# Score products of two attention layers: four 32-row products side by side in place of 128-row products against zero-padded keys

## The diff under test

`kz` and its DMA copies are gone. The two kinds of product become one step, `strips`: two score products of group g and two turned products of group g - 2 (`LEAD = 2`), each reading 32 rows of the stacked keys and queries; the four sit on four different groups of 32 rows and write four PSUM banks. A strip waits for what both of its halves need. Stacked queries and keys get four buffers each (three and two before), the maxima two, layer 1's gate results 13 slots (10 before). The planned times are new, and at most phases the number of expert chunks per group is uneven (`SPLIT`).

```diff
-SIL0, SIL1 = 6, 10
+SIL0, SIL1 = 6, 13
+STACKS = 4
+LEAD = 2
-LEN0, LEN1, GAP, LENT = 24.0, 34.8, 27.0, 22.0
+LEN0, LEN1, GAP, LENT = 23.28, 34.8, 27.0, 22.0
...
+SPLIT = [(4, 5, 4, 3), (10, 10, 9, 7)]
+def strips_at(g, u):
+    w, d = window(g - LEAD)
+    z = PLAN[(g - LEAD) // HALF] if g - LEAD >= NG else PLAN[2]
+    return w + d * (z["score"] + z["score_step"] * u)
...
-        qst = sb("qst", [P, 3, TOK], F32R)
-        kst = sb("kst", [P, 2, TOK], F32R)
+        qst = sb("qst", [P, STACKS, TOK], F32R)
+        kst = sb("kst", [P, STACKS, TOK], F32R)
-        kz = sb("kz", [P, 3, HG, TOK], F32R)
...
-                    for j in range(HG):
-                        q = slice(32 * j, 32 * j + 32)
-                        sp.dma_start(kz[q, n % 3, j, :].bitcast(F32), kst[q, n % 2, :].bitcast(F32))\
-                            .then_inc(kz_in[n % 3], 16)
...
-                elif kind == "score":
+                elif kind == "strips":
                     g, u = divmod(n, PAIRS)
-                    q, j = u // 2, 2 * (u % 2)
-                    if u == 0:
-                        pe.wait_ge(*keys(g))
-                        wait(pe, "q_r", g + 1)
-                    wait(pe, "s_red", n)
-                    for k in range(2):
-                        last = mm(ps[:, B_S + k, :], qst[:, g % 3, q * P:(q + 1) * P], kz[:, g % 3, j + k, :],
-                                  start=True, stop=True)
-                    last.then_inc(S["s_mm"], 1)
+                    q, j, i = u // 2, 2 * (u % 2), 2 - 2 * (u % 2)
+                    if g < GROUPS:
+                        if u == 0:
+                            wait(pe, "k_r", g + 1)
+                            wait(pe, "q_r", g + 1)
+                        wait(pe, "s_red", n)
+                    m = n - LEAD * PAIRS
+                    if m >= 0:
+                        if u == 0:
+                            wait(pe, "sh_q", g - LEAD + 1)
+                        if m == 0:
+                            wait(pe, "p_log", NB)
+                        if m <= HALF * PAIRS:
+                            wait(pe, "p_r", m)
+                        else:
+                            wait(pe, "y_p", m - HALF * PAIRS)
+                    if g < GROUPS:
+                        for k in range(2):
+                            r = slice(32 * (j + k), 32 * (j + k) + 32)
+                            last = mm(ps[:, B_S + k, :], qst[r, g % STACKS, q * P:(q + 1) * P], kst[r, g % STACKS, :],
+                                      start=True, stop=True)
+                        last.then_inc(S["s_mm"], 1)
+                    if m >= 0:
+                        for k in range(2):
+                            r = slice(32 * (i + k), 32 * (i + k) + 32)
+                            last = mm(ps[:, B_T + k, :], kst[r, (g - LEAD) % STACKS, q * P:(q + 1) * P],
+                                      qst[r, (g - LEAD) % STACKS, :], start=True, stop=True)
+                        last.then_inc(S["st_mm"], 1)
...
-                elif kind == "turned":
-                    g, u = divmod(n, PAIRS)
-                    q, j = u // 2, 2 * (u % 2)
-                    if u == 0:
-                        wait(pe, "sh_q", g + 1)
...
-                    if n <= HALF * PAIRS:
-                        wait(pe, "p_r", n)
-                    else:
-                        wait(pe, "y_p", n - HALF * PAIRS)
-                    for k in range(2):
-                        last = mm(ps[:, B_T + k, :], kz[:, g % 3, j + k, q * P:(q + 1) * P], qst[:, g % 3, :],
-                                  start=True, stop=True)
-                    last.then_inc(S["st_mm"], 1)
```

More of the change, by code:

```diff
@@ L129, in window @@
     return LEN0 * HALF + GAP + LEN1 * (GROUPS + 1 - HALF) + 8.0 + LENT * (w - GROUPS - 1), LENT
[L134 to L146, removed]
@@ new lines @@
+PLAN = [{"k": -0.35, "q": -0.2, "score": 0.24, "score_step": 0.092, "shift": 0.5, "pv": 3.421, "out": 1.112,
+         "out_tr": 1.159, "v": 0.057, "a_tr": 0.2, "proj": 0.3, "mean": 0.433, "var": 0.586, "route": 0.754,
+         "route_exp2": 1.25, "route5": 1.29, "w_tr": 1.4, "gate": 0.01, "gate_step": 0.032, "up": 0.6,
+         "up_step": 0.182, "weigh": 3.0, "down": 2.8},
+        {"k": -0.607, "q": -0.5, "score": -0.4, "score_step": 0.115, "shift": 0.5, "ln": 0.493,
+         "ln_step": 0.128, "pv": 4.8, "out": 0.963, "out_tr": 0.9, "v": 0.204, "a_tr": 0.103, "proj": 0.126,
+         "mean": 0.317, "var": 0.514, "route": 0.66, "route5": 0.92, "w_tr": 1.042, "mean0": -3.675,
+         "var0": -3.356, "gate": 0.01, "gate_step": 0.038, "up": 0.356, "up_step": 0.064, "weigh": 1.24,
+         "down": 4.373},
+        {"score": 0.04, "score_step": 0.127},
+        {"gate": 0.252, "gate_step": 0.044, "up": 0.619, "up_step": 0.128, "weigh": 2.271, "down": 2.969},
+        {"gate": 0.049, "gate_step": 0.111, "up": 0.208, "up_step": 0.112, "weigh": 4.915, "down": 2.809}]
@@ L149, in program, with place @@
+SPLIT = [(4, 5, 4, 3), (10, 10, 9, 7)]
+def place(p, c):
+    split = SPLIT[layer(p)] if p != NB - 1 and p < PHASES - 1 else (CHUNKS[layer(p)] // NG,) * NG
+    k = 0
+    while c >= split[k]:
+        c -= split[k]
+        k += 1
+    return k, c
+def strips_at(g, u):
+    w, d = window(g - LEAD)
+    z = PLAN[(g - LEAD) // HALF] if g - LEAD >= NG else PLAN[2]
+    return w + d * (z["score"] + z["score_step"] * u)
 def program():
@@ L157, in program @@
     for i in range(NB):
-        t = -48 + 3.0 * i
+        t = -66 + 3.0 * i
         for k, (kind, dt) in enumerate((("p_load", -20.0), ("p_mean", 0.0), ("p_cent", 1.5), ("p_sq", 2.6), ("p_var", 3.6),
@@ L161, in program @@
             put(t + dt, kind, i)
-    put(-43, "modulate", 0)
+    put(-61, "modulate", 0)
     for i in range(NB):
-        put(-10 + 2.0 * i, "p_sum", i)
+        put(-28 + 2.0 * i, "p_sum", i)
     t0, d0 = window(0)
@@ L188, in program @@
         w, d = window(g)
-        z = PLAN[l] if g > NG else PLAN[2]
-        a = w + d * z["k"]
+        z = PLAN[l]
+        ws, ds = window(g - LEAD)
+        a = ws + ds * z["k"]
         put(a, "k_mm", g)
@@ L193, in program @@
         put(a + 2.0, "k_lo", g)
-        put(a + 2.5, "k_spread", g)
-        a = w + d * z["q"]
+        a = ws + ds * z["q"]
         put(a, "q_mm", g)
@@ L200, in program @@
             n = PAIRS * g + u
-            a = w + d * (z["score"] + z["score_step"] * u)
-            put(a, "score", n)
+            a = strips_at(g, u)
+            put(a, "strips", n)
             put(a + 0.6, "highest", n)
-            a = w + d * (z["turned"] + z["turned_step"] * u)
-            put(a, "turned", n)
+            a = strips_at(g + LEAD, u)
             if l == 0:
@@ L210, in program @@
                 put(a + 1.9, "cubic", n)
-        a = w + d * z["shift"]
+        a = strips_at(g, PAIRS) + z["shift"]
         put(a, "shift", g)
@@ L219, in program @@
             if l == 0:
-                a = w + d * (z["turned"] + z["turned_step"] * (2 * k + 1)) + z["pv"]
+                a = strips_at(g + LEAD, 2 * k + 1) + z["pv"]
             else:
@@ L269, in program @@
             put(a + 1.6, "w_store", p)
+    for n in range(PAIRS * GROUPS, PAIRS * (GROUPS + LEAD)):
+        put(strips_at(n // PAIRS, n % PAIRS), "strips", n)
     for p in range(NB, PHASES):
@@ L273, in program @@
         z = PLAN[1]
-        a = w + d * z["mean0"] if p > NB else window(29)[0] - 2
+        a = w + d * z["mean0"] if p > NB else window(28)[0] - 2
         put(a - 15, "xn_load", p)
@@ L278, in program @@
         put(a + 1.8, "sq0", p)
-        a = w + d * z["var0"] if p > NB else window(29)[0] + 12
+        a = w + d * z["var0"] if p > NB else window(28)[0] + 12
         put(a - 1.0, "var0", p)
@@ L282, in program @@
         put(a + 1.6, "norm0", p)
-    put(window(29)[0] + 14, "aw_load", 0)
-    put(window(29)[0] + 17, "aw_scale", 0)
+    a = window(HALF - 1 - LEAD)[0] + LEN0 * max(PLAN[0]["k"], PLAN[0]["q"]) + 1.5
+    put(a, "aw_load", 0)
+    put(a + 4, "aw_scale", 0)
     for p in range(PHASES):
         l = layer(p)
-        per = CHUNKS[l] // NG
         for c in range(CHUNKS[l]):
             n = chunk0(p) + c
-            w, d = window(NG * p + NG + 1 + c // per)
-            i = c % per
+            k, i = place(p, c)
+            w, d = window(NG * p + NG + 1 + k)
             z = PLAN[l] if p < NB - 1 or NB <= p < PHASES - 1 else PLAN[3 if p < NB else 4]
@@ L319, in program @@
     return [(kind, n) for _, _, kind, n in out]
-SHARED_BANKS = {"k_mm": ("k_lo", "k_hi", "k_spread"), "q_mm": ("q_lo", "q_hi"), "v_mm": ("v_copy",),
+SHARED_BANKS = {"k_mm": ("k_lo", "k_hi"), "q_mm": ("q_lo", "q_hi"), "v_mm": ("v_copy",),
                 "shift_tr": ("shift_lo", "shift_hi", "shift_add"), "o_tr": ("heads",), "a_tr": ("a_copy",),
@@ L435, in bass_adaln_two_layers_kernel @@
         stg, shi, slo = sil[:, 6:8, :], sil[:, 8, :], sil[:, 9, :]
-        qst = sb("qst", [P, 3, TOK], F32R)
-        kst = sb("kst", [P, 2, TOK], F32R)
```

(48 more changed lines are left out.)

## The program it belongs to

```python
# layer 0, per head
attn = einsum('bhnd,bhmd->bhnm', q, k) * (SCALE / TEMPERATURE)
attn = attn * alpha + beta
attn = softmax(attn, axis=-1) * gamma
out = einsum('bhnm,bhmd->bhnd', attn, enhanced_v)
# layer 1, per head
attn = einsum('bhsd,bhtd->bhst', q, k) * scale
logits = attn - max(attn)
s = where(logits >= 0, 1 + x*(1 + 0.5*x*(1 + x/3)), 1 / (1 - x*(1 - 0.5*x*(1 - x/3))))   # x = logits
attn = s / sum(s)
out = einsum('bhst,bhtd->bhsd', attn, v)
```

## Where the time went without the edit

| what | before |
|---|---|
| median of three runs | 2369.69 us |
| the profiled execution's own time | 2375.41 us |
| its span in the trace | 2373.6 us |
| TensorE busy, share of the span | 2147.8 us, 90% |
| VectorE busy | 1596.9 us, 67% |
| ScalarE busy | 1644.8 us, 69% |
| GpSimd busy | 630.2 us, 27% |
| chain that ended last: TensorE, ScalarE, VectorE | 59%, 18%, 11% |
| key copies by DMA (kz from kst) | 256 issues of 64 KB, 2.0 us to landing |

### One profiled run, no edit

How to read it: one execution, slowest core, us unless ns; L and a number is a source line. 1 busy time by engine, 2 the same in 40 slices (tenths; PEclk the granted TensorE clock), 3 DMA queues, 4 the chain that set the end, 5 groups by cost and what they waited for, 6 DMA issues and landing times.

```text
span 2373.6 us, 27594 instructions
## 1 busy us (share of the span) xinstructions
PE 2147.8 (90%) x8784; PEld 1194.7 (50%) x8784; DVE 1596.9 (67%) x2384; ACT 1644.8 (69%) x1742; POOL 630.2 (27%) x509
## 2 busy tenths in 40 slices
PE   6788999999998998778899999999999999999899
PEld 2334555555554544434455554555554554555456
DVE  4665657565666665767777877777777778777443
ACT  3555656565555655687888888897888888887832
POOL 2202231323231321121223132132322232231335
PEclk8999999999999999889999999999999999999999
DMA  4322342434333332122244444453443444444556
GB/s 132 85 74 88 97 123 80 138 89 122 105 110 89 117 90 78 29 73 64 81 142 141 126 145 123 126 166 118 130 143 117 154 129 130 134 135 131 164 180 200
DMA packets 165774, 278.81 MB, mean 117 GB/s; under 512 B 19008, under 2 KB 52672, under 8 KB 165632
## 3 DMA queue, kind: packets, MB, share of 16 engines
q1 hardware_dynamic: 164336, 275.86, 38.6%
q10 hardware_dynamic: 1296, 1.20, 0.1%
HBM read 241.73 MB, written 21.89 MB: 111 GB/s over the span
## 4 chain that ended last, share of the span: by engine, by line
PE 59%; ACT 18%; DVE 11%; issue 7%; DMA 2%; SPq 1%; POOL 1%; ACTq 0%; DVEq 0%; POOLq 0%
PE ps L853 10%; PE ps L742 7%; PE ps L843 7%; PE ps L780 7%; PE ps L763 7%; PE ps L844 6%; PE ps L845 6%; ACT pr L951 5%; PE ps L725 4%; DVE mx L1156 3%; ACT pr L945 3%; ACT pr L958 3%; ACT L875 3%; ACT pr L943 2%; PE ps L749 1%
## 5 line engine op out<-in xcount | busy, mean ns | idle before, releaser
L1156 DVE TENSOR_REDUCE mx<-ps 128x2 f32<-128x1024 f32 x512 | 626.1, 1223 | 283.0 <-PE ps L742 279.1
L632 POOL TENSOR_TENSOR sil<-sil,wbr 128x512 f32<-128x512 f32 x384 | 493.9, 1303 | 521.2 <-ACT sil L1016 325.2
L853 PE MATMUL ps<-sil,wl 128*128 128x512 f32 x832 | 438.7, 609 | 33.7 <-DVE sil L1259 33.3
L742 PE MATMUL ps<-kz,qst 128*128 128x512 f32 x1024 | 411.1, 483 | 26.9 <-DVE mx L1156 26.8
L1016 ACT ACTIVATE sil<-ps 128x512 f32<-128x512 f32 x416 | 248.3, 597 | 260.8 <-PE ps L845 257.8
L843 PE MATMUL ps<-hhi,wl 128*128 128x512 f32 x832 | 406.4, 488 | 19.2 <-DVE shr L1179 5.9
L763 PE MATMUL ps<-qst,kz 128*128 128x512 f32 x1024 | 385.1, 458 | 39.6 <-DVE pr L1185 19.8
L1259 DVE TENSOR_TENSOR sil<-sil,ps 128x512 f32<-128x512 f32 x416 | 284.1, 683 | 166.3 <-PE ps L845 118.2
L1185 DVE SCALAR_TENSOR_TENSOR pr<-pr,ps 128x1024 f32<-128x1024 f32 x256 | 311.2, 1215 | 117.1 <-ACT pr L945 116.6
L943 ACT ACTIVATE pr<-ps 128x1024 f32<-128x1024 f32 x256 | 261.4, 1021 | 180.6 <-PE ps L763 180.4
L625 POOL TENSOR_TENSOR qst<-qst,shr 128x512 fp32r<-128x512 f32 x64 | 81.9, 1280 | 1013.3 <-DVE shr L1179 1013.3
(11 more groups left out here) (162 smaller groups left out, 1695.9 us busy)
## 6 DMA issues: line engine op xcount, KB each, us to landing
wl<-wsc SPq DMA_DIRECT2D x416, 320.0 KB, 3.0
wbr<-w_rows SPq DMA_DIRECT2D x320, 256.0 KB, 3.6
kz<-kst SPq DMA_DIRECT2D x256, 64.0 KB, 2.0
wsc<-sil SPq DMA_DIRECT2D x52, 256.0 KB, 3.7
sil<-in_ffg SPq DMA_DIRECT2D x13, 256.0 KB, 3.2
wsc<-in_ffd SPq DMA_DIRECT2D x13, 256.0 KB, 4.1
sil<-in_ffu SPq DMA_DIRECT2D x13, 256.0 KB, 3.2
pr<-in_xT SPq DMA_DIRECT2D x8, 256.0 KB, 2.7
```

Source lines behind the costliest of these rows:

```text
L632: nc.gpsimd.tensor_tensor(v, v, wbr[:, e % WBR, :], ALU.mult).then_inc(S["t_r"], 1)
L742: last = mm(ps[:, B_S + k, :], qst[:, g % 3, q * P:(q + 1) * P], kz[:, g % 3, j + k, :], start=True, stop=True)
L853: mm(ps[:, B_ACC, :], wl[:, n % RING, 4, :].bitcast(F32), sil[:, sil_slot(n), :], start=(c == 0), stop=(c == CHUNKS[layer(p)] - 1)).then_i ...
L1156: ve.tensor_reduce(mx[:, q, j:j + 2], ps[:, B_S:B_S + 2, :], AX.X, ALU.max).then_inc(S["s_red"], 1)
```

## Forecast, written ahead of the run

TensorE was taken to bound both attention stages, ScalarE limiting the payout in layer 1. Of 215 us freed on TensorE, about three quarters, 160 us, were counted as kept, giving 2210 us, range 2110 to 2300 us.

## Measured

The edit saved 2.5% of the run time.

The kernel after the change takes 2308.18 us (median of four runs, 2300.58 to 2311.57) against 2369.77 us: a ratio of 0.9745, 95% interval 0.9726 to 0.9763, so 61.6 us or 2.6% faster. The forecast was 2210 us, 2110 to 2300.

What follows compares the result with a forecast made beforehand.

Steps and rivals of the forecast that it cites:

- the copy of the keys off the path: Key copies by DMA: claimed off the path, so removing them only shortens the way from keys to scores; no gain counted.
- four products on four row groups at 0.50 us: Score and turned products on TensorE: four side by side take about 0.50 us, step included, against 0.92 us for two pairs.
- 215: TensorE time freed by the strips: 0.42 us in each of 512, 215 us in all.
- TensorE's savings paid out nearly in full in layer 0: Attention stages: TensorE's savings kept nearly in full in layer 0, only in part in layer 1, where ScalarE is 83% busy.
- three quarters: Share of the 215 us counted as kept, 160 us; the rest lost to ScalarE in layer 1 and new waits.
- strongest way to the other side: Coupled waits in TensorE's order: 0.5 us in each of 512 strips loses 256 us, about 2410 us; chance of slower 0.08.

## Review

### Why the prediction was wrong

The direction was right and the size was not: 61.6 us were gained where 160 were forecast, and the time lies above the range. Counted in this order, two causes make the measured outcome. First, the padded copies are gone: the kernel of before with its old order of steps and products at full height, but without the copies and with a third buffer for the stacked keys, took 2333.9 us, 37.4 us less than before. Second, four products side by side, in the new order, bring 25.7 us more, down to 2308.2 us: in the traced executions 50 us gained in layer 1 (1289.8 to 1239.6 us), against 33 us lost in layer 0 (904.1 to 937.4 us), where TensorE waits between its steps and its clock falls, and about 6 us gained behind layer 1 (22.5 us in all there). So more than half of the gain came from a change that the forecast put at nothing: that the time came as near as it did is partly luck.

- The forecast had the copy of the keys off the path and its removal at nothing in the sum. This step failed, to the forecast's advantage. The copies held back, in the Sync engine's order, the store and loads of the routing weights on which a down product waits once a phase in layer 0: 27.3 us of TensorE's waits from 200 to 900 us before, 7.0 us without the copies, and the granted clock there rose from 0.98 to 1.00. TensorE's waits alone name VectorE's gate product; the queue's timeline shows the store behind the copies, issued 1.70 us after its data were ready and 0.07 us without them. Whether the third buffer has a part in it was not run apart.
- The forecast priced four products on four row groups at 0.50 us, the step into the form included. The overlap was right, the price was about 0.64 us: 0.43 to 0.44 inside and 0.2 for the steps into and out of the form. The 0.50 us is four times the 0.12 us of the weighted sum's narrow products and has no room for the step that it was said to include; with the 0.09 us that the forecast had read for it, it would have been 0.59 us, and the step out of the form was not counted. The saving in each of the 512 steps is 0.28 us, 143 us in place of 215. The Trainium skill, in "TensorE: Matmul & The Clock Gate", section "Part 3: Packing small matmuls — row/col tiling", has 3.07 times for four products of 32 rows. Here it was 0.92 to 0.43 us, 2.1 times, and 1.4 times with the steps; the measurement decides. "TensorEngine Tiling (Array Packing)", "Key Properties", in the Trainium skill says that a change of tiling mode drains TensorE; the trace agrees, with 0.10 us more ahead of a step of four and 0.12 us more behind it.
- The forecast had TensorE's savings paid out nearly in full in layer 0, because TensorE bounds it, and only in part in layer 1 because of ScalarE. It came out the other way round, and this is the step that cost most. The new steps stand so close in layer 0 that they wait for each other's results: from 200 us to the end of its stage TensorE waited 39.5 us for VectorE's maxima and 19.7 us for ScalarE's exponential in front of them, where in the old order without copies it was 2.4 and 3.4 us (200 to 900 us). After such waits the granted clock falls to half: 0.91 in layer 0, 0.98 before. With useless products put into 24 of these waits the clock stayed at 1.00 from 200 us on and layer 0 ended 29.3 us earlier, at 908.1 us, which is nearly all of the 33 us. It did not end before the 904.1 us of the old order without copies: even at the full clock the waits and the new order left nothing of the 72 us that 256 such steps should save (an estimate at 0.28 us each). The forecast's three quarters had no term for the clock. In layer 1 about 50 of 72 us came; the longest waits in front of the new steps there were for VectorE's cubic (60.1 us in 36 waits), and whether ScalarE is a bound was not tested.
- The forecast's strongest way to the other side was the coupling, one step waiting for both the maximum and the exponential or cubic of the one before, priced at 256 us. The kind of loss was right, the price too high: the new order with full-height products took 78 us more than the old order without copies, 72.8 us of it in layer 0, and letting the two halves of a step wait apart gave 15 us back, most of it in layer 0, where the granted clock rose from 0.93 to 0.95. The rest of the 78 us belongs to the new order and its planned times, two groups' lead included, and was not taken apart.

Side by side against full height, in the same new order, the form itself gave 104 us (2412.1 to 2308.2). It is the largest single term of the change, and most of it pays for the order that makes it possible.

### What to carry to other kernels

Read the waits of a DMA queue before calling a transfer off the path: what stands behind it in the queue may be on it. Price a packed group of products with the steps on both sides, and put as many products as fit between them, since here two cost as much as four (0.43 us). A saving on the busiest engine is not paid out where its steps then wait for each other's results: count the time from one such step through the other engines to the next. Where a faster TensorE will only wait, look at the granted clock: the time saved there can be paid back by the next products at half clock. Filling such waits with useless products gave 23 us here; filling them with useful ones was not tried.

### What the runs showed of the hardware beyond that

- A step of two products on two row groups takes as long as one of four on four, 0.43 us at full clock, where two at full height take 0.46 us.
- With the same order and nearly the same idle time in front of these steps (155.5 and 158.2 us) the mean granted clock was 0.981 with full-height products and 0.932 with 32-row products side by side. Whether the fewer rows or the shorter busy time makes the difference was not separated.
- Four DMA issues from ScalarE held it for 2.44 us, 0.61 us each; four from the Sync engine took 2.41 us.
- The Sync engine's queue waited 16.7 us, in six waits from 200 to 900 us, for a 16 KB store that stood behind four 64 KB copies. Without the copies it was 8.1 us, and with the same copies issued from ScalarE's queue 8.9 us, also in six waits.
